# Transposing DMA transfers replaced by VectorE turns, a pass through memory and TensorE in a recurrent attention and feed-forward kernel

## The diff under test

A second, rearranged copy "xp" of x and rearranged rows of the weights let VectorE turn tokens in 32x32 blocks instead of a transposing transfer; the statistics of a token are then gathered from four groups of partitions. The read-outs are normalized chunk by chunk, stored to DRAM, read back in four quarters of 32 partitions and turned by VectorE; those of the first and last stage are turned by TensorE. The keys are turned by TensorE in every stage. The halving of wvt becomes a scale of the relu, the decays of the first two stages are summed by TensorE instead of passing through DRAM, and the order of the first two stages is rewritten on all engines. The core of the diff:

```diff
-            def tokens_by_feature(c):
...
-            def out_by_feature(c):
+            def save_out(c):
                 j = c % 2
                 w.wait_ge(S["v_osc"], 4 * c + 4)
...
-                e.dma_start_transpose(out=oT[j][:].rearrange("p (i t) -> p i t", i=8), in_=o_bf[j][:]
...
+                w.wait_ge(S["d_oq%d" % j], 64 * (c // 2 - 1))
+                e.dma_start(out=o_d[j], in_=o_bf[j][:]).then_inc(S["d_os%d" % j], 16)
+
+            def out_by_quarter(c):
+
+                s, j = c // 2 + 1, c % 2
+                w.wait_ge(S["d_os%d" % j], 16 * (s - 1))
+                w.wait_ge(S["v_oT"], c - 2)
+                if s < NS - 1:
+                    w.wait_ge(S["t_r"], 4 * s + 4)
+                else:
+                    w.wait_ge(S["v_xT"], 2 * NS)
+                for n in range(4):
+                    e.dma_start(out=oq_of(s)[32 * n:32 * n + 32, j * 1024:(j + 1) * 1024].rearrange(
+                        "t (g f) -> t g f", g=4), in_=o_d[j].rearrange(
+                        "(g t) (n f) -> n t g f", g=4, n=4)[n]).then_inc(S["d_oq%d" % j], 16)
...
-            def keys_by_token(s):
...
-                e.dma_start_transpose(out=kT[:].rearrange("p (n f) -> p n f", n=16), in_=k_buf[:]
-                                      ).then_inc(S["d_kT"], 16)
...
+                store(c)
+            for c in (6, 7):
+                load_x(c)
+            for s in range(2, NS):
+                save_out(2 * s - 2)
+                save_out(2 * s - 1)
+                out_by_quarter(2 * s - 2)
+                out_by_quarter(2 * s - 1)
+                last_gates(s)
+                if s < NS - 2:
                     load_x(2 * s + 4)
                     load_x(2 * s + 5)
-                last_gates(s)
                 store(2 * s - 2)
                 store(2 * s - 1)
-                if s == 1:
-                    load_x(6)
-                    load_x(7)
...
@@ -479,7 +503,12 @@
 
             def wo(c, h2):
                 w.wait_ge(S["d_wo"], 16)
-                w.wait_ge(S["d_oT%d" % (c % 2)], 16 * (c // 2 + 1))
+                if c < 2:
+                    w.wait_ge(S["s_oT"], c + 1)
+                elif c < NCH - 2:
+                    w.wait_ge(S["v_oT"], c - 1)
+                else:
+                    w.wait_ge(S["s_lT"], 1 + 2 * (c % 2))
                 by_token("wo", 2 * c + h2, h2, w_sb["wo"],
                          lambda d: oT[c % 2][:, d * 128:(d + 1) * 128])
 
...
+            def last_gates(s):
+
+                w.wait_ge(S["s_e"], 2)
+                w.wait_ge(S["s_ocp"], 2 * s)
+                w.wait_ge(S["v_G"], 2 * s)
+                w.wait_ge(S["v_Gv"], 4 * s)
+                total = utri[:, 127:128]
+                e.matmul(out=pO[0][:], lhsT=total.to_broadcast([128, 128]), rhs=l_hi[:], start=True, stop=False)
+                e.matmul(out=pO[0][:], lhsT=total.to_broadcast([128, 128]), rhs=l_lo[:], start=False, stop=True)
+                for n in range(4):
+                    e.matmul(out=pO[1][:, n:n + 1], lhsT=l_hi[:, n * 128:(n + 1) * 128], rhs=total,
+                             start=True, stop=False)
+                    m = e.matmul(out=pO[1][:, n:n + 1], lhsT=l_lo[:, n * 128:(n + 1) * 128], rhs=total,
+                                 start=False, stop=True)
+                m.then_inc(S["t_last"], 1)
+
             def scores(c):
                 s, j = c // 2, c % 2
-                w.wait_ge(S["s_k"], 4 * s + 4)
+                w.wait_ge(S["s_k"], COUNT["k", 4 * s + 3])
                 if j == 0:
...
+            def first_out(c):
+                w.wait_ge(S["v_osc"], 4 * c + 4)
+                w.wait_ge(S["s_kT"], 4)
+                w.wait_ge(S["v_PtT"], 4 + 2 * c)
                 for i in range(8):
                     m = e.transpose(out=pT[:, i * 128:(i + 1) * 128],
-                                    in_=k_cols(0, n * 1024 + i * 128, 128), identity=identb[:])
-                m.then_inc(S["t_xT"], 1)
-
-            first_tokens(0)
-            first_tokens(1)
+                                    in_=by_tile(o_bf[c][:])[:, i], identity=identb[:])
+                m.then_inc(S["t_oT"], 1)
+
+            def last_out(j, tiles, bank, n):
+                w.wait_ge(S["v_osc"], 4 * (NCH - 2 + j) + 4)
+                w.wait_ge(S["v_PtT"], 2 * NCH)
+                w.wait_ge(S["v_bm"], NCH)
+                w.wait_ge(S["s_lT"], min(n, 1))
+                for i in tiles:
+                    m = e.transpose(out=bank[:, i * 128:(i + 1) * 128],
+                                    in_=by_tile(o_bf[j][:])[:, i], identity=identb[:])
+                m.then_inc(S["t_lT"], 1)
...
+                k(s, 0)
+                k(s, 1)
+            k(0, 2)
+            k(0, 3)
+            keys_by_token(0, 0)
+            k(1, 2)
+            keys_by_token(0, 1)
             gates(0)
+            k(1, 3)
+            gates(1)
             scores(0)
-            gates(1)
-            for g in range(4):
-                v(0, g)
+            v(0, 0)
+            scores(1)
+            v(0, 2)
             decays(0)
-            scores(1)
-            for g in range(3):
-                v(1, g)
+            last_gates(0)
+            v(1, 0)
+            v(1, 2)
             slots_by_slot(0)
+            v(0, 1)
+            logits(0)
+            v(0, 3)
+            updates(0)
+            v(1, 1)
+            weights_by_slot(0)
+            v(1, 3)
+            r(0, 0)
+            token_weights(0)
+            r(0, 2)
+            read_out(0)
+            logits(1)
+            r(1, 0)
+            r(1, 2)
+            updates(1)
+            weights_by_slot(1)
+            r(0, 1)
+            decays(1)
+            last_gates(1)
+            r(0, 3)
+            token_weights(1)
+            keys_by_token(1, 0)
+            r(1, 1)
+            r(1, 3)
+            read_out(1)
+            keys_by_token(1, 1)
+            scores(2)
             kf(0, 0)
             kf(0, 1)
-            logits(0)
-            updates(0)
+            scores(3)
+            first_out(0)
             kf(0, 2)
+            slots_by_slot(1)
             kf(0, 3)
-            weights_by_slot(0)
...
-                for g in range(4):
-                    r(s, g)
+                r(s, 0)
+                keys_by_token(s, 0)
+                r(s, 1)
+                r(s, 2)
+                keys_by_token(s, 1)
...
-                        seq(e.bn_stats(out=bst[:, 12 * j + 6 * b:12 * j + 6 * b + 6],
-                                       in_=x_of(2 * s + j)[:, b * 512:(b + 1) * 512]))
+                    for g in range(4):
+                        o = 24 * j + 6 * g
+                        seq(e.bn_stats(out=bst[:, o:o + 6], in_=x_of(2 * s + j)[:, g * 256:g * 256 + 256]))
                 after()
-                for j in (0, 1):
-                    seq(e.bn_aggr(out=mv[:, 2 * j:2 * j + 2], in_=bst[:, 12 * j:12 * j + 12]))
+                b4 = linv[:, 0:192].rearrange("p (g n k) -> p g n k", g=8, n=4)
+                for n in range(4):
+                    seq(e.tensor_copy(out=b4[0:32, :, n, :], in_=bst[32 * n:32 * n + 32, :].rearrange(
+                        "p (g k) -> p g k", g=8)))
                 after()
-                e.tensor_scalar_mul(out=negm[:], in0=mv[:].rearrange("p (j n) -> p j n", j=2)[:, :, 0],
+                for g in range(8):
+                    seq(e.bn_aggr(out=mv[0:32, 2 * g:2 * g + 2], in_=linv[0:32, 24 * g:24 * g + 24]))
+                after()
+                for n in (1, 2, 3):
+                    seq(e.tensor_copy(out=mv[32 * n:32 * n + 32, :], in_=mv[0:32, :]))
+                after()
+                e.tensor_scalar_mul(out=negm[:], in0=mv[:].rearrange("p (g n) -> p g n", g=8)[:, :, 0],
                                     scalar1=-1.0).then_inc(S["v_ln"], 1)
+
+            def tokens_by_feature(c):
+                s, j = c // 2, c % 2
+                w.wait_ge(S["g_xn"], c + 1)
+                if s > 1:
+                    w.wait_ge(S["t_v"], 8 if s == 2 else 4 * (s - 1))
+                    w.wait_ge(S["t_f"], s - 1)
+                    w.wait_ge(S["s_ssq"], 8)
+                e.transpose(out=blocks(xnT3[s % 2][:, :, 16 + j * 128:144 + j * 128]),
+                            in_=xn_bf[:, j * 1024:(j + 1) * 1024].rearrange("p (g i a) -> p g i a", g=4, i=8)
+                            ).then_inc(S["v_xT"], 1)
+
+            def out_by_feature(c):
+                s, j = c // 2 + 1, c % 2
+                w.wait_ge(S["d_oq%d" % j], 64 * (s - 1))
+                w.wait_ge(S["t_wo"], 2 * (c - 1))
+                e.transpose(out=blocks(oT[j][:].rearrange("p (i t) -> p i t", i=8)),
+                            in_=oq_of(s)[:, j * 1024:(j + 1) * 1024].rearrange("p (g a i) -> p g i a", g=4, i=8)
+                            ).then_inc(S["v_oT"], 1)
 
             def weights(c):
...
-            def halve_wvt(h2):
-                w.wait_ge(S["d_wvt%d" % h2], 16)
-                for n in (0, 1):
```

(259 more changed lines are left out.)

273 lines of the change are left out of this document (116 added, 157 removed).

## What the kernel has to compute

```python
def _L0_attn_ref(x, Wq, Wk, Wv, Wf, g_norm_w, Wo):      # H=4 heads, K=V=256, M=64 slots
    q = _swish((x @ Wq).reshape(b, t, H, K)); k = _swish((x @ Wk).reshape(b, t, H, K))
    v = (x @ Wv).reshape(b, t, H, V)
    f = jax.nn.log_sigmoid((x @ Wf).reshape(b, t, H, M)) / 8.0
    s = 1.0 - jnp.exp(f)
    # per token: hk = hk*exp(f) + k s^T;  p = softmax(q*scale @ hk);  hv = hv*exp(f) + s v^T;  o = p @ hv
    o = _gsa_recurrence(q, k, v, s, f, scale=K ** (-0.5))
    o = o * jax.lax.rsqrt(jnp.mean(o * o, axis=-1, keepdims=True) + NORM_EPS) * g_norm_w
    return o.reshape(b, t, H * V) @ Wo
def _L0_ffn_ref(x, W_r, W_k, W_v, mu_r, mu_k):           # x_prev: the token before
    xr = mu_r * x + (1.0 - mu_r) * x_prev
    xk = mu_k * x + (1.0 - mu_k) * x_prev
    return jax.nn.sigmoid(xr @ W_r.T) * (jnp.square(jax.nn.relu(xk @ W_k.T)) @ W_v.T)
xn = _layernorm(x)
return x + attn(xn) + ffn(xn)
```

## The kernel as it stood

| | before |
|---|---|
| time, median of 3 runs (lowest to highest) | 968.29 us (967.44 to 973.82) |
| the profiled execution's own time | 964.65 us |
| its span on the core shown | 963.0 us |
| spans of the 8 cores | 956.9 to 963.0 us |
| TensorE (PE) busy | 921.6 us, 96% |
| VectorE (DVE) busy | 581.7 us, 60% |
| ScalarE (ACT) busy | 398.8 us, 41% |
| GpSimd (POOL) busy | 149.9 us, 16% |
| chain that ended last: PE, DMA, issue | 85%, 6%, 5% |

### Profiler output for the unedited kernel

The page is one execution under the profiler, slowest core; times in us unless marked ns, Lnnn a source line. Parts: engine busy times, 40 slices in busy tenths (PEclk is TensorE's granted clock), DMA queues, the critical chain, the costliest instruction groups (busy, mean ns, idle before and its releaser), DMA issues.

```text
span 963.0 us, 19912 instructions; the slowest of 8 cores (956.9 to 963.0 us)
## 1 busy us (share of the span) xinstructions
PE 921.6 (96%) x6916; PEld 612.0 (64%) x6916; DVE 581.7 (60%) x1295; ACT 398.8 (41%) x859; POOL 149.9 (16%) x142
## 2 busy tenths in 40 slices
PE   2899769999999999999999999999999999999997
PEld 1666446667675766767576676756657675666763
DVE  3612577556584765658476465846657575665763
ACT  1345323535254452534436253443624344352642
POOL 2201220120202111020211202021120201112010
PEclk9899889999999999999999999999999999999999
DMA  9999945251535425252441536244143523413334
GB/s 172 155 165 163 167 80 143 60 136 37 143 59 93 102 46 140 47 144 45 110 100 37 138 59 141 47 97 113 35 133 66 142 46 80 129 34 89 67 69 118
DMA packets 130530, 95.01 MB, mean 99 GB/s; under 512 B 105584, under 2 KB 110960, under 8 KB 130432
## 3 DMA queue, kind: packets, MB, share of 16 engines
q1 hardware_dynamic: 115424, 61.76, 25.7%
q0 software_dynamic: 15008, 31.98, 21.1%
HBM read 68.53 MB, written 16.81 MB: 89 GB/s over the span
## 4 chain that ended last, share of the span: by engine, by line
PE 85%; DMA 6%; issue 5%; DVE 2%; POOL 1%; SPq 0%; DVEq 0%; ACT 0%; POOLq 0%; ACTq 0%
PE pD L439 42%; PE pD L427 31%; DMA wvt_sb<-wvt 3%; PE pL L493 3%; DMA t_r<-x 2%; PE pO L608 2%; PE pO L611 1%; PE pA L517 1%; PE pO L567 1%; DMA oT<-o_bf 1%; PE pL L545 1%; PE pA L592 1%; PE pO L560 1%; PE pT L579 1%; DVE o_bf L925 1%
## 5 line engine op out<-in xcount | busy, mean ns | idle before, releaser
L439 PE MATMUL pD<-wo_sb,oT 128*128 128x512 bf16 x512 | 120.2, 389 | 9.7 <-DMA oT<-o_bf 9.5
L427 PE MATMUL pD<-xnT,wq_sb 128*128 128x256 bf16 x1024 | 123.8, 279 | 5.9 <-DMA wq_sb<-wq 4.6
L439 PE MATMUL pD<-wvt_sb,kact 128*128 128x512 bf16 x512 | 119.7, 383 | 3.6 <-DVE wvt_sb L1039 3.6
L427 PE MATMUL pD<-xnT,wk_sb 128*128 128x256 bf16 x1024 | 116.9, 273 | 0.0
L427 PEld LDWEIGHTS pD<-xnT,wq_sb 128*128 128x128 bf16 x1024 | 101.9, 100 | 23.0 <-issue 6.4
L439 PE MATMUL pD<-wv_sb,xnT 128*128 128x512 bf16 x512 | 115.4, 379 | 0.0
L427 PE MATMUL pD<-xk,wkt_sb 128*128 128x256 bf16 x960 | 112.2, 273 | 0.0
L427 PEld LDWEIGHTS pD<-xnT,wk_sb 128*128 128x128 bf16 x1024 | 100.1, 98 | 11.6
L439 PE MATMUL pD<-wrt_sb,xr 128*128 128x512 bf16 x480 | 106.4, 379 | 0.0
L375 POOL TENSOR_TENSOR kact<-krelu 128x512 bf16<-128x512 bf16 x64 | 67.0, 1047 | 210.0 <-ACT krelu L1272 210.0
L427 PEld LDWEIGHTS pD<-xk,wkt_sb 128*128 128x128 bf16 x960 | 91.5, 98 | 12.8 <-issue 3.0
(11 more groups left out here) (140 smaller groups left out, 1189.1 us busy)
## 6 DMA issues: line engine op xcount, KB each, us to landing
F<-x POOLq DMA_DIRECT2D x30, 512.0 KB, 6.1
out<-F SPq DMA_DIRECT2D x30, 512.0 KB, 4.8
xb<-x SPq DMA_DIRECT2D x28, 512.0 KB, 5.5
lbc<-lamrow SPq DMA_DIRECT2D x16, 256.0 KB, 3.8
wq_sb<-wq POOLq DMA_DIRECT2D x2, 1024.0 KB, 22.1
wk_sb<-wk POOLq DMA_DIRECT2D x1, 2048.0 KB, 27.1
wrt_sb<-wrt POOLq DMA_DIRECT2D x1, 2048.0 KB, 25.3
wv_sb<-wv POOLq DMA_DIRECT2D x1, 2048.0 KB, 31.7
```

Source lines behind the costliest of these rows:

```text
L427: m = e.matmul(out=bank[:, t2 * 256:(t2 + 1) * 256], lhsT=wt[:, d * 1024 + (2 * g + t2) * 128:d * 1024 + (2 * g + t2) * 128 + 128], rhs=sr ...
L439: m = e.matmul(out=bank[:], lhsT=src(d), rhs=wt[:, d * 1024 + h2 * 512:d * 1024 + h2 * 512 + 512], start=(d == 0), stop=(d == 7))
```

## Forecast, written ahead of the run

TensorE, busy 59.94 of 60 us from the third stage, was taken to set the time. 968 - 17 (start) - 2 (end) + 13 (keys) + 52 (read-out waits) = 1014, stated as 1012 us; range 978 to 1044.

## Measured

New time over old: 1.110, so slower.

| | before | after |
|---|---|---|
| time, median | 968.29 us | 1077.04 us |
| span of the core shown | 963.0 us | 1075.2 us |
| TensorE busy | 921.6 us, 96% | 966.7 us, 90% |
| VectorE busy | 581.7 us, 60% | 694.2 us, 65% |
| mean clock granted to TensorE, by core | 0.987 to 0.994 | 0.949 to 0.963 |

The changed kernel is slower: its time is 1.110 times that of before (95% interval 1.100 to 1.119). One of its three executions took 1211.8 us, with the cores of one die at a lower granted clock, and is left out of the comparison.

A forecast was written before the change was run, and what follows sets the result against it.

The forecast's parts named there:

- Direction and place: Whole kernel: slower, chance 0.79, through TensorE waiting in each of 13 stages for the first turned chunk of the read-outs.
- Length of the wait: TensorE before the first turned chunk: a wait of 4 us in each of 13 stages, 52 us.
- the landing: Quarter reads of the first chunk: their small pieces were estimated to take 2.5 us to land.
- the turn: VectorE's turn of the first chunk after its reads: estimated at 1.1 us for 1024 elements a lane.
- The step that failed: TensorE's waits for the first turned chunk: 4 us in 13 stages, entered in the sum as 52 us.
- Keys: TensorE, 14 stages: turning the keys adds 16 128x128 products a stage, about 0.9 us each stage, 13 us.
- Start: First two stages: attention moved ahead of products needing late weights fills TensorE's missing 57 + 68 matmuls; 17 us back.
- End: End of the kernel: TensorE no longer waits for the last transfer, 2 us back.

## Afterwards

### Why the prediction was wrong

The main cause of the loss is the new way of the read-outs: TensorE, which sets the time, stands still once a stage for the first turned chunk, and pays a second time with a low clock behind each standstill. With the read-outs alone put back on transposing transfers, and every other part of the change kept, the kernel took 971.9 us instead of 1077.0; 105 of the 109 us lost are theirs. And most of it is waiting, not work: with the queue, the first turn and the second turn merely put in another order, and all saves, reads and turns kept, it took 999.6 us in one execution.

- **Direction and place: right.** "Slower" was forecast, by a wait of TensorE for the first turned chunk, because the queue takes the second chunk's save ahead of the first chunk's reads. Swapping these two alone took the time to 1040.7 us.
- **Length of the wait: nearly right.** 4 us in 13 stages, 52 us, were forecast; the trace has 59.4 us, 4.57 each. In part the terms cancelled: the landing was priced at 2.5 us and the trace has 2.1, the turn at 1.1 us, and it took 1.99.
- **The step that failed: a wait was priced at its length.** The forecast added the length of the waits, 52 us, and had no term for the clock behind them. Behind a standstill of 4.17 us the granted clock was 0.55, and 16 products took 6.42 us instead of 3.62. The Trainium skill (TensorE: Matmul & The Clock Gate, "Part 1: The HAM clock gate") says that an idle array is gated to 1.2 GHz; the trace agrees. With the wait filled by 20 unused products the block behind it ran at clock 1.00 in 3.62 us, and the kernel, with more work to do, fell to 1059.5 us. That the low clock comes from the standstill is thus shown.

  The length of a stage gives the size: 64.91 - 56.64 = 8.27 us more, of which 0.88 are keys and 4.57 the wait, so 2.8 us are left for slow work, 37 us in 13 stages. The products behind the waits show nearly all of it: the 512 products wo took 150.8 us, and 116.0 with the read-outs put back, 34.8 us less. The forecast's sum was 46 us above the kernel before and the spans differ by 112.2. Of the 66 us between, 37 are this slow work, 13 the end, 10 the start and 7 the longer wait, and the keys cost about 2 less. Without the slow work the time would have been about 1040 us, an estimate by this division, inside the range of 978 to 1044.

  The trace of the kernel before already held this price. In its second stage TensorE stood still 4.80 us for read-outs; the same 16 products then took 6.50 us at a granted clock of 0.55, with next to no transfers running (start us, us, what; then the stretch: us, busy and instructions, clock, DMA share, GB/s):

```profile
132.83 6.50 PE L439 MATMUL pD<-wo_sb,oT 128*128 128x512 bf16 x16 [4.80 <-DMA oT<-o_bf]
```

```profile
132.83:139.33 6.50, 6.50 (x18) 0.55 0.00 1
```

- **Keys: right.** 13 us were forecast for turning them on TensorE; a stage grew by 0.88 us with the read-outs put back, 11 us in 13 stages.
- **Start: too much.** 17 us were to come back, 6.6 did by the first q products of stage 2 (152 us). The forecast counted 125 matmuls that were missing between 70 and 180 us. The changed kernel does 110 more there, but 68 of these are products that the change adds (32 turn keys, 16 turn the first read-outs, 20 sum decays), so at most 42 were work brought forward. The forecast also left out the first 70 us: there TensorE waits 22.0 us for the first weights and 10.1 for the second pair of chunks, whose q products start at 37.93 us instead of 32.06. From this delay of 5.9 us to the lead of 6.6 at 152 us the kernel gained 12.5 us. GpSimd stands before that pair's normalization with the issue of a weight load, from 27 to 32 us; that this is the cause was not tried.
- **End: wrong way.** From the q products of the last stage to the end, 2 us were to be gained and 11.3 were lost. In the last stage TensorE waits 5.9 us for softmax weights that VectorE makes only after the second turn. With the read-outs put back, the same stretch took 72.3 us instead of 79.3, and no such wait was above 0.5 us, so 7 of the 11.3 us went; the other 4 were not traced.

Several waits of this kind lie behind one another. Each time one was removed, the next one came out: removing the wait for the first turned chunk (59.4 us) uncovered 20.9 us for a PSUM bank, which VectorE emptied late because it stood waiting for the second chunk; and removing that left 21.7 us for the second turn. So the wait's length does not say what its removal gives: the first wait and the slow work behind it were priced at 97 us together, and with only that wait removed the kernel took 1008.2 us, 69 us less.

### What to carry to other kernels

On the engine that sets the time, price a wait by its length and by the slow work behind it; here a wait of 4.6 us cost 7.4. Look for that price in the trace of the kernel as it is: one wait there can show what many will cost. Before work is moved to a queue or an engine with a fixed order, write down what stands ahead of each item there: a swap of two lines on one queue was worth 36 us. When a wait is removed, look at once for the next one in the same chain.

### What the runs showed of the hardware that was not expected

- TensorE's clock after a standstill: with 4.2 us of it the next stretch was granted 0.55, and behind each of the 13 standstills of 4.0 to 5.2 us the 16 products took 6.0 to 6.5 us instead of 3.62. With about 2.4 us the clock fell in one stage (15 products in 5.08 us) and not in another (3.40 us), in one and the same run. The length alone did not decide: with both turns moved, 16 products took 5.30 us behind 2.06 us of standstill and 3.61 us behind 2.68 us.
- VectorE's turn of 128x1024 bf16 has two prices: 1.24 us for the tokens, read in contiguous runs, and 1.99 us for the read-outs, read with a step of eight elements. The two rows, from the groups of VectorE in the changed kernel (count, busy us, mean ns, idle before):

```profile
L929 DVE STREAM_TRANSPOSE oT<-xr 128x1024 bf16<-128x1024 bf16 x26 | 51.8, 1994 | 84.0 <-DMA xr<-readout 84.0
...
L921 DVE STREAM_TRANSPOSE xnT<-xn_bf 128x1024 bf16<-128x1024 bf16 x32 | 39.6, 1241 | 14.8 <-POOL xn_bf L386 14.4
```

The Trainium skill (VectorE: DVE Perf Modes, "The three transpose paths") gives 311 ns for 128x128 bf16, which would be an estimated 2.5 us for eight such tiles; both rows here are below it, and the measurement decides. The step is the difference between the two that the code shows; it was not tried by itself.
